# Three engines' orders inside one slot of a fused attention and feed-forward block: GpSimd, SyncE and ScalarE

**Profiler page.** One profiled execution on the slowest core, in us unless ns is written; L12 is line 12 of the kernel. 1 busy time (PEld: TensorE's weight loads), 2 busy tenths in 40 slices (PEclk: granted clock), 3 DMA queues, 4 the chain that ended last, 5 costly groups with the idle time before them and its releaser, 6 DMA issues.

```text
span 632.2 us, 7235 instructions
## 1 busy us (share of the span) xinstructions
PE 588.0 (93%) x2465; PEld 456.6 (72%) x2465; DVE 529.7 (84%) x858; ACT 423.0 (67%) x577; POOL 306.0 (48%) x259
## 2 busy tenths in 40 slices
PE   8988999889989899999999899899999899889995
PEld 7866788667868686786868677686867678667774
DVE  4688879798899798899989898999989886767466
ACT  4444756666958586695858668585877848595760
POOL 2572636362637456263746536364754625362440
PEclk7989999899999999999999999999999989999999
DMA  9322153757564655647654665754464454412200
GB/s 348 135 84 101 34 201 96 206 120 214 133 165 154 150 166 125 208 135 176 172 128 171 146 176 134 222 144 110 179 168 136 110 133 135 100 55 79 68 33 33
DMA packets 91764, 88.21 MB, mean 140 GB/s; under 512 B 70096, under 2 KB 70096, under 8 KB 91472
## 3 DMA queue, kind: packets, MB, share of 16 engines
q1 hardware_dynamic: 91440, 86.96, 48.6%
q10 hardware_dynamic: 288, 0.79, 0.3%
HBM read 50.87 MB, written 22.72 MB: 116 GB/s over the span
## 4 chain that ended last, share of the span: by engine, by line
DVE 41%; DMA 21%; PE 18%; ACT 9%; POOL 7%; issue 4%; SPq 1%; DVEq 0%; POOLq 0%; ACTq 0%
DMA by_token<-y_planes 12%; PE drive L1241 7%; DMA stat_rows_m<-moments_m 5%; PE pair L1203 4%; DVE state L933 4%; DVE m L889 4%; DVE z_lo L979 4%; POOL by_token L493 4%; PE fc_ps L1203 3%; DVE h_lo L984 3%; DVE stats_y L868 3%; ACT m L662 3%; DVE spikes L925 3%; DVE m_lo L968 2%; DVE y L889 2%
## 5 line engine op out<-in xcount | busy, mean ns | idle before, releaser
L487 POOL TENSOR_TENSOR sq_lo<-hidden_f,sq_hi 128x512 fp32r<-128x512 f32 x111 | 162.7, 1478 | 155.5 <-ACT sq_hi L634 155.5
L1241 PE MATMUL drive<-sq_hi,proj_hi 128*128 128x512 f32 x256 | 105.2, 411 | 24.2 <-DVE sq_lo L989 12.9
L1203 PE MATMUL fc_ps<-m_hi,fc_hi 128*128 128x512 f32 x256 | 103.4, 404 | 6.1 <-ACT hidden_f L623 5.5
L1203 PE MATMUL fc_ps<-m_hi,fc_lo 128*128 128x512 f32 x256 | 102.1, 399 | 0.0
L1241 PE MATMUL drive<-sq_lo,proj_hi 128*128 128x512 f32 x256 | 102.1, 399 | 0.0
L1241 PE MATMUL drive<-sq_hi,proj_lo 128*128 128x512 f32 x256 | 102.0, 398 | 0.0
L623 ACT ACTIVATE hidden_f<-fc_ps 128x512 f32<-128x512 f32 x128 | 74.9, 586 | 39.3 <-PE fc_ps L1203 39.1
L1241 PEld LDWEIGHTS drive<-sq_hi,proj_hi 128*128 128x128 f32 x256 | 48.5, 190 | 48.3 <-POOL sq_lo L487 17.5
L634 ACT ACTIVATE sq_hi<-hidden_f 128x512 fp32r<-128x512 f32 x128 | 80.6, 631 | 3.8 <-DVE hidden_f L998 0.2
L1203 PE MATMUL fc_ps<-m_lo,fc_hi 128*128 128x512 f32 x256 | 82.4, 403 | 0.6
L630 ACT ACTIVATE hidden_f<-hidden_f 128x512 f32<-128x512 f32 x124 | 78.3, 632 | 3.8
(11 more groups left out here) (129 smaller groups left out, 1099.2 us busy)
## 6 DMA issues: line engine op xcount, KB each, us to landing
xt<-x_tok SPq DMA_DIRECT2D x16, 512.0 KB, 5.8
xc<-x_ch SPq DMA_DIRECT2D x16, 512.0 KB, 7.0
rows_m<-stat_rows_m SPq DMA_DIRECT2D x15, 512.0 KB, 4.4
out_ch<-x SPq DMA_DIRECT2D x15, 512.0 KB, 5.3
h<-x_ch SPq DMA_DIRECT2D x14, 512.0 KB, 6.2
rows_x<-stat_rows_x SPq DMA_DIRECT2D x14, 512.0 KB, 5.0
x_planes<-by_token SPq DMA_DIRECT2D x14, 512.0 KB, 3.2
y_planes<-by_token SPq DMA_DIRECT2D x13, 512.0 KB, 2.8
```

The costliest lines, as they stand in the source:

```text
L487: nc.gpsimd.tensor_tensor(sq_lo[:, k, :], sq[:, k % SQ, :], sq_hi[:, k, :].bitcast(F32), ALU.subtract).then_inc(sq_lo_ready, 1)
L1203: last = nc.tensor.matmul(out, w[:, columns:columns + P], x, start=i == 0, stop=i == n - 1)
L1241: last = nc.tensor.matmul(half(drive, j), w[:, k, j * P:(j + 1) * P], x[:, k, :], start=k == 0 and i == 0, stop=k == F - 1 and i == 2)
```

**Old kernel.**

- median of 3 runs: 627.16 us (626.43 to 629.87)
- profiled execution, its own time: 633.99 us
- profiled execution, span: 632.2 us
- TensorE matmuls busy: 588.0 us (93%), 2465 matmuls
- VectorE busy: 529.7 us (84%)
- ScalarE busy: 423.0 us (67%)
- GpSimd busy: 306.0 us (48%)
- y_planes<-by_token, issue to landing, median: 2.8 us
- by_token<-y_planes (transposing), issue to landing, median: 6.3 us
- rows_m<-stat_rows_m, issue to landing, median: 4.4 us

**Computes.**

```python
h = _layernorm(x) * (1 + ca) + sa
q = (h @ Wq.T); v = (h @ Wv.T)
state = _decay_scan(v, decay)                 # state[t] = decay * state[t-1] + v[t]
y = _layernorm(q * state, ln_gamma, ln_beta) * silu(h @ Wg.T)
x = x + ga * (y @ Wo.T)
h = _layernorm(x) * (1 + cb) + sb             # called m in the kernel
hid = square(relu(h @ W_fc.T))                # 1024 wide: 8 chunks of 128 channels
drive = hid @ W_proj.T
# five steps of: mem = 0.9 * mem + drive - (mem > 1); the spikes are counted
x = x + gb * spikes / 5
```

**Modification.** On GpSimd the low part of chunk 5 is taken before the inverse deviation of y and not after it. On SyncE the transposing DMA of y's planes is issued before the read of m's statistics as rows, and not after it; the write of m's statistics stays ahead of both. On ScalarE the order of slot 1 changes: four chunks' relu run before y's affine step and not two, a fifth follows before z's high part, and TensorE runs the hidden products of seven chunks, not five, ahead of the attention's output product. In slot 13, the one slot that closes an attention tile (O) and begins none (A), y's affine step of tile 15 moves from the end of slot 12 to behind the relu of chunk 0, and z's high part from behind chunk 2 to the middle of chunk 0. No arithmetic is added or removed.

```diff
@@ SyncE, slot
                 if live(s, B):
                     statistics_out("m", s + B)
+                if live(s, A):
+                    planes_to_tokens(s + A)
                 if live(s, B):
                     statistics_in("m", s + B)
-                if live(s, A):
-                    planes_to_tokens(s + A)
                 if live(s, O):
                     x1_to_memory(s + O)
@@ GpSimd, slot
                 if live(s, 0):
                     low(s, 4)
+                if live(s, 0):
+                    low(s, 5)
                 if live(s, A):
                     inverse_std("y", s + A)
-                if live(s, 0):
-                    low(s, 5)
                 if live(s, 0) and not ends(s):
                     low(s, 6)
@@ ScalarE, slot
                 if s == 1:
-                    for k in range(2):
+                    for k in range(3):
                         hidden(s, k)
+                    hidden_relu(s, 3)
                     affine_y(s - 1)
-                    hidden_relu(s, 2)
-                    hidden_relu(s, 3)
+                    hidden_square(s, 3)
+                    hidden_relu(s, 4)
                     z_high(s)
-                    for k in range(2, 4):
-                        hidden_square(s, k)
-                        hidden_high(s, k)
+                    hidden_high(s, 3)
+                    hidden_square(s, 4)
+                    hidden_high(s, 4)
...
+                closing = live(s, O) and not live(s, A)
                 if live(s, 0) and s > 1:
                     hidden_relu(s, 0)
+                    if closing:
+                        affine_y(s - 1)
                     hidden_square(s, 0)
-                if live(s, A) and s > 1:
+                if closing:
+                    hidden_high(s, 0)
+                    hidden_relu(s, 1)
+                if live(s, O) and s > 1:
                     z_high(s)
-                if live(s, 0) and s > 1:
+                if closing:
+                    hidden_square(s, 1)
+                    hidden_high(s, 1)
+                    hidden(s, 2)
+                elif live(s, 0) and s > 1:
                     hidden_high(s, 0)
                     hidden(s, 1)
                     hidden(s, 2)
-                if live(s, O) and not live(s, A):
-                    z_high(s)
                 if live(s, A):
                     y_to_planes(s)
                 if live(s, 0):
-                    for k in range(4 if s == 1 else 3, 5):
+                    for k in range(5 if s == 1 else 3, 5):
                         hidden(s, k)
...
-                if live(s, A):
+                if live(s + 1, A):
                     affine_y(s)
@@ TensorE, slot
-                ahead = 5 if s == 1 else 3 if live(s, A) else 6
+                ahead = 7 if s == 1 else 3 if live(s, A) else 6
```

**Outcome.** New time over old: 0.961, so faster.

The changed kernel takes 603.80 us, median of 4 runs (601.88 to 604.42), against 627.81 us of the kernel before (median of 4, 626.43 to 629.87). The ratio is 0.961, with a 95% interval of 0.957 to 0.965: 24 us or 3.9% faster.

The account below looks back on a forecast made before the run. TensorE was taken as nearly full, 33.8 us of a 36.5 us slot, held back by VectorE's late slot end. Terms of 12, about 1, 2.5 and 0.5 us sum to 16 us; less 2 us, this gave 613 us, range 605 to 622 us.

Parts of the forecast that it names:

- Where TensorE's idle time came from: Slots 2 to 12: TensorE waits for the last chunks' low parts as VectorE's slot ends late; VectorE idles 22.1 us.
- The DMA's term: Before y's statistics: moving the transposing DMA removes most of 1.5 us idle a slot; 1.2 us in 10 slots, 12 us.
- The cap from TensorE: Steady slots: TensorE has as much to give back as the DMA's move gains, 1.2 us in each of 10 slots.
- GpSimd's term: Chunk 5 ahead of y's deviation: GpSimd's wait leaves TensorE's path, about 1 us not counted twice.
- Slots 1 and 13: Slot 13: TensorE's wait and part of VectorE's go, some 2.5 us; slot 1: 0.5 us, as VectorE's chain ends it.
- The deduction: 2 us taken off because m's rows come behind a transfer that occupies its queue for 3.42 us.
- the other side: m's rows arrive late, VectorE waits 1 us or more a slot beyond its gain, about 635 us; slower 0.06.

**Why the change was worth 24 us and not 14.**

**The main cause.** The kernel went from 627.8 to 603.8 us because in each steady slot VectorE's chain of work lost 2.2 to 2.5 us (24 us over eleven slots, or the slots of the two traces) and TensorE, which had been waiting at the end of it, became full. The chain got shorter in two places. The transposing read of y is issued ahead of the 512 KB read of m's rows, follows its planes by 3.18 us and not 4.31 us and lands 4.5 us after its issue and not 6.3 us, so VectorE's idle time before y's statistics (1.5 us a slot) goes. This part alone took the kernel from 628.3 to 610.2 us. And GpSimd's low part of chunk 5, moved ahead of the wait for y's deviation, runs while VectorE takes statistics, and no longer while it subtracts: one hold-up of 0.9 to 1.1 us less in each of ten slots. This part alone took the kernel from 628.3 to 619.7 us. With both the slot falls from 36.6 to 34.2 us, and 144 matmuls of about 0.235 us are 33.8 us of that; TensorE is idle for 0.7 us in 312 us. How much of the DMA's part comes from its earlier issue and how much from landing sooner, no run separates.

**Where TensorE's idle time came from: right.** The prediction said that TensorE waits for the low parts of the last chunks because VectorE's slot ends late, and that VectorE waits for the transposing DMA. With the DMA's order alone changed the wait before y's statistics was gone from all steady slots, and TensorE's wait for VectorE's chunk 7 fell from 11.6 to 6.6 us between 150 and 480 us.

**The DMA's term: mis-sized.** It was counted at 1.2 us in 10 slots, 12 us, out of 1.5 us of idle time, as if TensorE could give back no more. It is 18 us. Of VectorE's 22.1 us of waiting for this DMA 2.6 us are left in the changed kernel, 19.5 us less. Three things were left out of the count: the whole idle time comes back, not four fifths; slot 1 has it too (1.2 us); and slot 12, whose idle time of 5.9 us was set aside from the mean, was not put back into the sum, although in the two traces that slot got 4.1 us shorter (from the start of y's statistics in slot 11 to that in slot 12, 499.78 to 536.22 us against 474.86 to 507.16 us). These make up the 19.5 us (3.0, 1.2 and 3.2 us on top of 12). The cap from TensorE was too low as well: it was idle for 16.9 us in 328 us before, that is 1.9 us in each slot of 36.6 us by the windows, and a slot of 36.6 us less 33.8 us of matmuls leaves 2.8 us.

**GpSimd's term: the step that failed.** It was counted at 1 us for the whole kernel, as what TensorE's wait for GpSimd's low parts adds to the waits already counted. What the move shortens on VectorE was put at nothing. It is worth 8.6 us alone and 6.5 us on top of the DMA's part (610.2 to 603.6 us). TensorE's wait for GpSimd cannot be those 6.5 us: with the DMA's part alone it was gone between 150 and 480 us, and the 6.6 us for which TensorE still waited there were for VectorE. With GpSimd's move added that wait is gone too, h_lo is 0.91 us shorter in slot 5 and the slot is 0.91 us shorter. The cause is in a place that no list of waits shows, since VectorE, held up by GpSimd's access, counts as busy. The sign of it was in the trace before: h_lo, the same 128x1024 subtraction of two SBUF inputs, took 2.09 us in the slots and 1.19 us at its shortest, and two centring subtractions took 2.38 us where others of that shape took 1.28 us. Two runs with an instruction of GpSimd's that nobody waits for show the mechanism: a subtraction of two SBUF tensors at that place cost 12.3 us more than a memset there, and lengthened VectorE's instruction beside it by 1.09 us in each of ten slots. The Trainium skill, page "SBUF — State Buffer", section "Who interferes with whom", names both halves of it, the collision with GpSimd's reads and none with its mere writes; the two runs agree (1.09 us and nothing).

**Slots 1 and 13: the gain was forecast at 3 us and is nil.** Without ScalarE's and TensorE's new orders the kernel takes 603.6 us, with them 603.8 us. The text on the change puts z's high part of slot 13 in the middle of chunk 0; in the kernel it comes behind the relu of chunk 1. In slot 1 the wait of 2.91 us behind ScalarE fell to 0.70 us, but TensorE then stands 3.06 us before its first projection, waiting for VectorE's residual of the tile before. In slot 13 VectorE's wait of 3.97 us for z's high part fell to 0.26 us, but it then waits 1.40 and 0.55 us for the attention's output product, which comes behind six hidden chunks in TensorE's order, and the hidden chunks got waits of their own behind ScalarE (0.95 us twice; TensorE's waits for ScalarE in that slot were 1.77 and 0.36 us before). TensorE's and VectorE's timelines of the changed kernel, slots 1 and 13:

```profile
117.03 0.50 PE L1212 MATMUL fc_ps<-m_hi,fc_hi 128*128 128x512 f32 x1 [0.70 <-ACT hidden_f L623]
127.64 0.50 PE L1250 MATMUL drive<-sq_hi,proj_hi 128*128 128x512 f32 x1 [3.06 <-DVE x L951]
...
524.22 0.50 PE L1212 MATMUL fc_ps<-m_hi,fc_hi 128*128 128x512 f32 x1 [0.95 <-ACT hidden_f L623]
...
525.15 1.23 DVE L988 TENSOR_TENSOR z_lo<-y,z_hi 128x1024 fp32r<-128x1024 f32 x1 [0.26 <-ACT z_hi L687]
...
531.87 0.75 DVE L962 SCALAR_TENSOR_TENSOR x<-pair,mod,xc 128x512 f32<-128x512 f32 x1 [1.40 <-PE pair L1212]
```

For slot 1 the prediction saw this (0.5 us for 2.91 us); for slot 13 it did not (2.5 us).

**The deduction and the other side.** 2 us were taken off for m's rows, which nothing in the runs bears out, and the strongest case for slower was that m's rows come late behind the transposing DMA. They don't: VectorE's waits for them are 5.5 us in all after and 6.2 us before, and nearly all of that lies in slot 14, where there is no transposing DMA of y. They are issued 2.57 us behind the transposing DMA in slot 5, land in 4.7 us (4.4 us before) and are read 7.9 us after their issue.

**The sum.** Forecast: 12 + 1 + 3 - 2 = 14 us. Measured: 18.1 for the DMA, 6.5 for GpSimd on top of it, 0 for ScalarE, 24 us. The parts of this sum come from two sets of runs (24.6 us with both, 24.0 us for the whole change). The direction and the mechanism of the larger part were right, its size was 6 us short and GpSimd's 5.5 us short, and the time came out 1.2 us under the range of 605 to 622 us. The parts save 26.6 us one by one and 24.6 us together, but each of these savings is uncertain by about 3 us, so the 2.0 us may be no more than noise. TensorE's own work as a floor would fit too, with 0.7 us of idle time left; no run tests it.

**What to carry to other kernels.**

Look for one instruction shape of VectorE with two durations before trusting the list of waits, and for what GpSimd does beside the longer one: a two-input subtraction that takes 2.09 us in one place and 1.19 us in another was held up by GpSimd here, and that time is gained by moving GpSimd's work under a stretch of statistics, not by making anything wait less. When an idle time in a loop through all engines is removed, count all of it in every slot that has it, the odd ones too, up to the bottleneck engine's own work (here 33.8 us of a 36.6 us slot). A wait of a single slot that is not the one that ends last comes back as another wait.

**What the runs showed of the hardware.**

A VectorE subtraction with two SBUF inputs and a GpSimd subtraction that reads SBUF behave as if they ran one after the other: 0.90 us more for h_lo, 1.10 us more for the pair that centres m, and GpSimd's own two subtractions took 3.53 us where 2.56 us is usual for two. Small GpSimd instructions are held up as well: a sum of 128x4 took 1.09 us beside h_lo and 0.20 us otherwise. VectorE's statistics of y, on one SBUF input, are not held up (1.39 us with a GpSimd subtraction beside nearly all of it, 1.41 us before with GpSimd idle), and a GpSimd memset of 128x512 holds up nothing (0.53 us, and VectorE's pair 2.40 against 2.39 us). A transposing DMA issued ahead of a 512 KB read of rows lands in 4.5 us, where it took 6.3 us behind it, while that read is only 0.3 us slower for coming second.
